# Local attention in units of two blocks: V placed by DMAs, scores in 64-row tiles, the tile loop unrolled

**Profiler page.** How to read it: one execution, slowest core, us unless ns; L and a number is a source line. 1 busy time by engine, 2 the same in 40 slices (tenths; PEclk the granted TensorE clock), 3 DMA queues, 4 the chain that set the end, 5 groups by cost and what they waited for, 6 DMA issues and landing times. The chain is left out here.

```text
span 1685.5 us, 33315 instructions
## 1 busy us (share of the span) xinstructions
PE 1504.4 (89%) x13424; PEld 923.5 (55%) x13424; DVE 843.1 (50%) x1804; ACT 774.8 (46%) x1751; POOL 432.3 (26%) x524
## 2 busy tenths in 40 slices
PE   6668888788888888785999999999999999999997
PEld 3334444344444444332666666667666676666664
DVE  2367888887888888766545114121141131411402
ACT  1448888788787888765551221112111111112110
POOL 1156555545354555530221000000000000000000
PEclk9789999999999999987899999999999999999999
DMA  9211111111111111012662102001020020100100
GB/s 349 81 63 39 52 51 52 52 51 37 39 41 51 51 52 39 29 73 77 214 224 84 42 1 76 1 14 63 1 76 1 1 76 1 58 19 1 51 1 25
DMA packets 32895, 97.30 MB, mean 58 GB/s; under 512 B 4848, under 2 KB 5616, under 8 KB 32752
## 3 DMA queue, kind: packets, MB, share of 16 engines
q1 hardware_dynamic: 27280, 81.90, 13.8%
q10 hardware_dynamic: 5472, 13.31, 2.1%
HBM read 76.32 MB, written 18.87 MB: 56 GB/s over the span
## 5 line engine op out<-in xcount | busy, mean ns | idle before, releaser
L473 ACT ACTIVATE vbd<-tbank 32x128 f32<-32x128 f32 x1024 | 274.8, 268 | 62.6 <-PE tbank L778 39.3
L1144 DVE TENSOR_TENSOR hT<-h,hT 128x512 bf16<-128x512 f32 x80 | 55.1, 697 | 464.2 <-ACT hT L1070 463.4
L1309 PE MATMUL yb<-down_hi,hT 128*128 128x512 bf16 x1024 | 238.8, 379 | 0.0
L1091 ACT ACTIVATE h<-ub 128x512 f32<-128x512 f32 x64 | 38.2, 597 | 424.2 <-PE ub L1292 424.2
L373 POOL TENSOR_SCALAR kz<-kp,headmask 128x528 f32<-128x528 f32 (+1 forms) x256 | 194.5, 780 | 0.0
L1309 PEld LDWEIGHTS yb<-down_hi,hT 128*128 128x128 bf16 x1024 | 100.2, 98 | 110.9
L1292 PE MATMUL ub<-xT_hi,up_hi 128*128 128x256 bf16 x1024 | 132.8, 273 | 9.7 <-DVE h L1209 9.7
L1292 PE MATMUL ub<-xT_lo,up_hi 128*128 128x256 bf16 x1024 | 132.7, 273 | 0.0
L1292 PE MATMUL ub<-xT_hi,up_lo 128*128 128x256 bf16 x1024 | 132.7, 273 | 0.0
L1309 PE MATMUL yb<-down_lo,hT 128*128 128x512 bf16 x512 | 121.0, 379 | 0.0
L1046 POOL TENSOR_TENSOR st<-st,neg_half 128x1 f32<-128x1 f32 x16 | 23.4, 1462 | 377.1 <-DVE st L1121 377.1
(11 more groups left out here) (207 smaller groups left out, 2533.7 us busy)
## 6 DMA issues: line engine op xcount, KB each, us to landing
x_tiles<-in_x SPq DMA_DIRECT2D x16, 512.0 KB, 4.3
ctxa<-in_ctx SPq DMA_DIRECT2D x16, 512.0 KB, 5.4
ctxc<-in_ctx SPq DMA_DIRECT2D x16, 512.0 KB, 3.7
x_scratch<-x3o ACTq DMA_DIRECT2D x16, 512.0 KB, 2.9
x_tiles<-x_scratch SPq DMA_DIRECT2D x16, 512.0 KB, 5.6
x3o<-x_scratch SPq DMA_DIRECT2D x8, 512.0 KB, 4.7
res<-x_scratch SPq DMA_DIRECT2D x8, 512.0 KB, 3.9
out<-x3o SPq DMA_DIRECT2D x8, 512.0 KB, 2.6
```

The lines of the kernel that those rows point to most:

```text
L473: act.activation(vbd[j % 2][k][r, u, :, 0:HD], vwin[r, P * k:P * k + P].rearrange("p (h d) -> p h d", d=HD), ACT.Copy).then_inc(S["vbd_rea ...
L1091: act.activation(h32[b][:], ub[:, b, :], ACT.Relu).then_inc(S["relu_done"], 1)
L1144: dve.tensor_tensor(half_[:, 1, :], h32[b][:], half_[:, 0, :], ALU.subtract).then_inc(S["hid_lo"], 1)
L1309: ins = pe.matmul(yb[:, r, HALF * h:HALF * h + HALF], hT[n % 2][:, xa, k, P * r:P * r + P], w[wa][:, k0 + k, HALF * h:HALF * h + HALF], st ...
```

**Starting point.**

- time before, median of 3 runs (lowest to highest): 1685.38 us (1685.09 to 1687.05)
- profiled execution: its own time, and its span: 1687.33 us, 1685.5 us
- PE busy: 1504.4 us, 89%
- VectorE (DVE) busy: 843.1 us, 50%
- ScalarE (ACT) busy: 774.8 us, 46%
- GpSimd (POOL) busy: 432.3 us, 26%
- instructions: 33315
- DMA packets, MB: 32895, 97.30

**Reference program.**

```python
x = x + tanh(g_xattn[0]) * xattn0(ctx, ctx, layernorm(x))    # 128x128 scores over 1024 positions
x = x + tanh(g_ffn[0]) * quantised_ffn(layernorm(x))         # 1024 -> 512 -> 1024
x = x + tanh(g_xattn[1]) * local_attention(layernorm(x), ctx)
x = x + tanh(g_ffn[1]) * routed_ffn(layernorm(x))            # 1024 -> 2048 -> 1024, layernorm

def local_attention(x, cond):
    q, k, v = Wq @ x + bq, Wk @ cond + bk, Wv @ cond + bv
    k, v = pad(k, 8, 7), pad(v, 8, 7)
    idx = arange(T)[:, None] + arange(16)[None, :]
    k_win, v_win = k[:, :, idx], v[:, :, idx]                # per head, 16 neighbours of each position
    attn = softmax(einsum('bhdt,bhdtw->bhtw', q, k_win) * 16 ** -0.5)
    return Wo @ einsum('bhtw,bhdtw->bhdt', attn, v_win) + bo
```

**Patch.** The local attention of a tile now runs in 4 units of two blocks.

- V: the projection takes ctx as the stationary operand and Wv as the moving one, so that V arrives transposed, without the bias. For a unit it gives three windows: one for each block (its positions at their own offsets), and one for the positions of both blocks that are left over, from a gathered copy of ctx that the host lays out. ScalarE copies the three out in one instruction, and 12 to 14 DMAs of the SP queue copy its pieces into the block-diagonal buffers `vown` and `vmix`. The bias of V goes into the bias of the output projection.
- Scores: K is masked into four copies instead of eight, and the matmuls use tiles of 64 rows and 32 columns, the upper 64 rows into one bank, the lower into the other.
- VectorE's reductions, subtractions, divisions and transposes take a unit at a time; ScalarE's exponentials are two for a unit. The tile of transposed probabilities has 96 columns for a head and two blocks, instead of 64 for one block.
- Rounding and normalising (`xb`, `xn2`, `qx`) move from VectorE to ScalarE. ctx comes transposed from the host, so that its transposes and their copy are gone.
- The loop over tiles is unrolled in full.

```diff
-def steps(eng, tiles, lag, step):
-    lead = lag + 2
-    for i in range(lead):
-        step(i, i % 2, i // 2)
-    with eng.Fori(lead // 2, tiles // 2 - 1) as turn:
-        for parity in range(2):
-            step(turn * 2 + parity, parity, turn)
-    for i in range(tiles - 2, tiles + lag):
+def steps(tiles, lag, step):
+    for i in range(tiles + lag):
         step(i, i % 2, i // 2)
 
...
+            ctxc = [sb(f"ctxc{p}", [P, UP]) for p in range(2)]
+            cmix = sb("cmix", [P, UNITS, P])
+            roundc, nroundc, neg_inv, pos_inv, epsc = (sb(n, [P, 1]) for n in ("roundc", "nroundc", "neg_inv", "pos_inv",
+                                                                                "epsc"))
             ctxa = [sb(f"ctxa{p}", [P, D]) for p in range(2)]
             x1 = [sb(f"x1_{p}", [P, D]) for p in range(2)]
             x2 = [sb(f"x2_{p}", [P, D]) for p in range(2)]
-            vbd = [[sb(f"vbd{p}{k}", [P, 4, HEADS, HD + 1]) for k in range(2)] for p in range(2)]
-            probs = [sb(f"probs{p}", [P, HEADS, 64]) for p in range(2)]
+            vT = [sb(f"vT{p}", [P, 3, HEADS, HD + 1]) for p in range(2)]
+            vown = [sb(f"vown{p}", [P, 2, 4, HEADS, HD + 1]) for p in range(2)]
+            vmix = [sb(f"vmix{p}", [P, 2, 4, HEADS, HD + 1]) for p in range(2)]
+            probs = [sb(f"probs{p}", [P, HEADS, MIXED]) for p in range(2)]
             kp = sb("kp", [P, UP])
-            vp = sb("vp", [P, UV])
...
+                def place_v(c, u):
+                    n, q = c * UNITS + u, u % 2
+                    arrived = S[f"v_in{q}"]
+                    sp.wait_ge(S["vT_copied"], n + 1)
+                    if n >= 2:
+                        sp.wait_ge(S["pv_done"], n - 1)
+                    for s in range(4):
+                        r = slice(SUB * s, SUB * s + SUB)
+                        if u == 0 and s == 0:
+                            sp.dma_start(vown[q][0:PAD, 0, s], nbv[:]).then_inc(arrived, 16)
+                            sp.dma_start(vown[q][PAD:SUB, 0, s], vT[q][PAD:SUB, 0]).then_inc(arrived, 16)
+                            sp.dma_start(vown[q][r, 1, s], vT[q][r, 1]).then_inc(arrived, 16)
+                        elif u == UNITS - 1 and s == 3:
+                            sp.dma_start(vown[q][r, 0, s], vT[q][r, 0]).then_inc(arrived, 16)
+                            sp.dma_start(vown[q][SUB * s:P - PAD + 1, 1, s], vT[q][SUB * s:P - PAD + 1, 1]) \
+                                .then_inc(arrived, 16)
+                            sp.dma_start(vown[q][P - PAD + 1:P, 1, s], nbv[0:PAD - 1]).then_inc(arrived, 16)
+                        else:
+                            sp.dma_start(vown[q][r, :, s], vT[q][r, 0:2]).then_inc(arrived, 16)
+                        for blk in range(2):
+                            r2 = slice(SUB * s + 16 * blk, SUB * s + 16 * blk + 16)
+                            sp.dma_start(vmix[q][r2, blk, s], vT[q][r2, 2]).then_inc(arrived, 16)
                 def step(i, p, turn):
                     (a, b, d, c, e), (A, B, DD, C, E) = tiles_of(i)
-                    if A and not (isinstance(i, int) and i == 0):
-                        if positive(a - 1):
...
+                        place_v(c, 0)
+                        place_v(c, 1)
+                    if i + 1 < T:
+                        sp.wait_ge(S["sim_done"], i + 1)
+                        sp.dma_start(ctxT[:], ctx_t[i + 1]).then_inc(ctxT_in, 16)
+                    if C:
+                        place_v(c, 2)
+                        place_v(c, 3)
+                    if C:
+                        sp.wait_ge(S["vT_done"], UNITS * (c + 1))
+                    if live(i - 1, T) and i > 1:
+                        sp.dma_start(ctxc[1 - p][:, PAD:PAD + D], ctx_in[i - 1]).then_inc(S[f"ctxc_in{1 - p}"], 16)
+                    if live(i - 2, T):
+                        sp.dma_start(cmix[:], ctx_mix[i - 2].rearrange("p (u n) -> p u n", u=UNITS)) \
+                            .then_inc(S["cmix_in"], 16)
...
                 def masks(lo, hi, name):
                     pool.tensor_tensor(spare[:], half[:], half[:], ALU.add)
-                    for h in range(HEADS):
+                    for h in range(H4):
                         pool.tensor_scalar(kz[:, h, lo:hi], kp[:, lo:hi], headmask[:, h:h + 1], 1.0, ALU.mult, ALU.mult) \
...
+                def copy_v(c, u):
+                    n, q = c * UNITS + u, u % 2
+                    act.wait_ge(S["vT_done"], n + 1)
+                    if n >= 2:
+                        act.wait_ge(S[f"v_in{q}"], v_loads(n - 2))
+                    act.activation(vT[q][:].rearrange("p w h d -> p (w h) d")[:, :, 0:HD],
+                                   tbank[:, 0:3 * P].rearrange("p (v d) -> p v d", d=HD), ACT.Copy) \
+                        .then_inc(S["vT_copied"], 1)
+                def exponential(c, u):
+                    n, q = c * UNITS + u, u % 2
+                    act.wait_ge(S["shifted_ready"], n + 1)
+                    if n >= 2:
+                        act.wait_ge(S["probsT_ready"], n - 1)
+                    for blk in range(2):
+                        o = (SPAN + 2) * blk
+                        ins = act.activation(probs[q][:, :, o:o + SPAN],
+                                             shifted[:].rearrange("p (h b) w -> p h b w", b=2)[:, :, blk, :], ACT.Exp)
+                    ins.then_inc(S["probs_ready"], 1)
...
+                        if b:
+                            act.wait_ge(S["xs_ready"], 2 * b)
+                        act.activation(xb[:], x1[1 - p][:], ACT.Identity, bias=stats[1][:, 13:14],
+                                       scale=stats[1][:, 15:16]).then_inc(S["xb_ready"], 1)
+                    if C:
+                        copy_v(c, 0)
...
+                def subtract_max(c, u):
+                    n, q = c * UNITS + u, u % 2
+                    dve.wait_ge(S["s_done"], n + 1)
+                    sj = sbank[:, :, 0:HEADS * SPAN].rearrange("p r (h w) -> p r h w", w=SPAN)
+                    dve.tensor_reduce(top[q][:], sj, AX.X, ALU.max).then_inc(oc_.sem, oc_.up())
+                    dve.wait_ge(oc_.sem, oc_.count())
+                    if n:
+                        dve.wait_ge(S["probs_ready"], n)
+                    dve.tensor_tensor(shifted[:].rearrange("p (r h) w -> p r h w", r=2), sj,
+                                      top[q][:].unsqueeze(3).broadcast_to([P, 2, HEADS, SPAN]), ALU.subtract) \
+                        .then_inc(S["shifted_ready"], 1)
+                def turn_probs(c, u):
+                    n, q = c * UNITS + u, u % 2
+                    dve.wait_ge(S["probs_ready"], n + 1)
+                    if n >= 2:
+                        dve.wait_ge(S["pv_done"], n - 1)
+                    dve.transpose(probsT[q][:].rearrange("p h k t -> p (h k t)"),
+                                  probs[q][:].rearrange("p h w -> p (h w)")).then_inc(S["probsT_ready"], 1)
+                def divide(c, u):
+                    n = c * UNITS + u
+                    dve.wait_ge(S["pv_done"], n + 1)
+                    pv = pvbank[:, 0:16 * (HD + 1)].rearrange("p (q s d) -> p q s d", q=2, s=8)
+                    dve.reciprocal(rden[:].unsqueeze(3), pv[:, :, :, HD:HD + 1]).then_inc(S["rden_ready"], 1)
+                    dve.wait_ge(S["rden_ready"], n + 1)
+                    dve.tensor_tensor(pvn[:].rearrange("p s q d -> p q s d"), pv[:, :, :, 0:HD],
+                                      rden[:].unsqueeze(3).broadcast_to([P, 2, 8, HD]), ALU.mult) \
+                        .then_inc(S["pv_read"], 1)
+                    dve.wait_ge(S["pv_read"], n + 1)
+                    if u == 0 and c >= 2:
+                        dve.wait_ge(S["o_done"], c - 1)
...
-                def scores(j, c):
-                    n = c * NB + j
-                    if j == 0:
+                def scores(c, u):
+                    n = c * UNITS + u
+                    if u == 0:
                         pe.wait_ge(S["q_copied"], c + 1)
-                        pe.wait_ge(S["kz0_ready"], HEADS * (c + 1))
-                    if j == 4:
-                        pe.wait_ge(S["kz1_ready"], HEADS * (c + 1))
-                    if positive(n - 1):
-                        pe.wait_ge(S["shifted_ready"], n - 1)
-                    pe.matmul(sbank[:, j % 2, 0:HEADS * SPAN], identb[:], band[:].rearrange("p h w -> p (h w)"),
-                              start=True, stop=False, skip_group_check=True)
-                    for u in range(4):
-                        t0 = P * j + SUB * u
-                        ins = pe.matmul(sbank[SUB * u:SUB * u + SUB, j % 2, 0:HEADS * SPAN], qsb[:, t0:t0 + SUB],
-                                        kz[:, :, t0:t0 + SPAN], start=False, stop=True, skip_group_check=True)
+                        pe.wait_ge(S["kz0_ready"], H4 * (c + 1))
+                    if u == 2:
+                        pe.wait_ge(S["kz1_ready"], H4 * (c + 1))
+                    if n:
```

(240 more changed lines are left out.)

675 lines of the change are left out of this document (217 added, 458 removed).

**After the run.** The kernel now needs 7.7% more time.

With the change the kernel takes 1816.05 us (median of 4 runs, 1805.36 to 1821.79), against 1685.24 us before: a ratio of 1.0769, 95% interval 1.0716 to 1.0822. It is slower by 131 us, where 110 us less were forecast.

The account below looks back on a forecast made before the run. VectorE was to set the pace: 32 to 33 us a tile, 34.5 with 2 us allowed for DMAs. 6 us less over fifteen tiles is 90 us, plus 20 guessed, giving 1575 us, range 1525 to 1635.

Parts of the forecast that it names:

- What the engines need: First part: with engines 84% busy as before, a tile takes 32 to 33 us instead of 40.5.
- fill, drain and the turns of the hardware loop: Outside the steady tile period: a guessed 20 us less for the whole kernel.
- ScalarE's work: First part: wide V copies replace 64 small ones, four passes come from VectorE; 34 us a tile falls to some 22.
- VectorE's: First part: four passes leave and larger instructions save starts; an estimated 27 to 28 us a tile.
- Which engine is the fullest then: First part after the change: VectorE sets the pace at 27 to 28 us a tile; PE is estimated at 26 us.
- The scores: PE, first part: 1.2 us a block, 9.6 us a tile, halves if the 64-row tiles run side by side.
- The price of an issue: SP queue, first part: 52 DMAs a tile at about 0.34 us each are 18 us, below the tile period.
- What covers it: DMAs between V copy and multiplication land some 2.9 us later; two buffers cover this in part, 2 us a tile allowed.
- The other side: SP queue: at 0.8 us an issue, 52 take 42 us a tile and pace the pipeline, about 1710 us; chance of slower 0.06.

**Why the prediction was wrong.**

The main cause of the measured outcome: the changed kernel issues 52 DMAs for V in each tile on one queue, at about 0.66 us each. With the other loads the queue has some 39 us of issue in a tile, and for 10.4 us more it stops and waits until the next windows of V have been projected and copied out. So a tile takes 49.5 us in the middle of the first part, and 48.1 us on the average of its fifteen intervals, instead of 40.5. With V moved in 8 DMAs for a tile instead of 52 (the same bytes, put into the first block of each buffer only, and every engine's work as in the change), a tile took 34.0 us on average and the kernel 1581.12 us, against 1816.05 us with the change and 1685.24 us before.

- **What the engines need: right in the sum, in part by luck.** The prediction took the engines to need 32 to 33 us a tile, and 34.5 with an allowance for the DMAs; another 20 us in all were a guess for fill, drain and the turns of the hardware loop. With V in 8 DMAs the average was 34.0 us, and the first x3o came 10 us earlier than before. But in the middle a tile then took 35.3 us. The average of 40.5 us before contains three intervals of 47 to 48 us, every second one from 301 to 526 us, beside others of about 40.6; the gain on these three alone is some 22 us more than on three others, and the average of 34.0 has it in it. That the loop's turns made them long fits the loop's two tiles an iteration, but was not tried. ScalarE's work was forecast at 22 us a tile and measured 21.6 (122.37 of 200 us, times 35.3), VectorE's at 27 to 28 and measured 29.4.
- **Which engine is the fullest then: wrong, at little cost.** Forecast was VectorE; with V in 8 DMAs it was PE, 94% busy, 33.4 us a tile instead of the estimated 26. The scores fell to a little less than half, as forecast: to 1.07 us for a unit of two blocks (433.54 to 434.61 us) from 1.2 us for one block. But multiplying by V takes 2.4 us for a unit at the full clock, 9.6 us a tile, against 0.72 us for a block before, 5.8 us a tile, and the prediction had no term for that. That the sum fitted with another engine in front is luck.
- **The price of an issue: the step that failed.** The prediction set 52 DMAs at about 0.34 us, 18 us a tile, from the one store of x3o, and called that below the period. Most pieces of V take 0.55 to 0.80 us, and an issue with its gap 0.66 us, so they are 34 us. Bytes hardly matter here: with one row for each DMA the median issue was still 0.59 to 0.63 us and the kernel took 1797.91 us. One of 128 rows took 0.62 us, in the run with 8 DMAs for a tile. The Trainium skill, DMA: Bandwidth & Descriptors, "Rules for kernel authors", says to coalesce many small transfers; the trace agrees, with an average of 34.0 us a tile for 8 DMAs against 48.1 for 52. The Trainium skill, on the same page under "Issuing engines are not separate DMA queues", calls the time to initiate a DMA usually small relative to the DMA itself; here it was not small: the 14 DMAs of one unit took 9.3 us to issue (446.7 to 456.0 us), and where PE stood waiting for a unit it began to multiply 1.2 us after the last issue had ended (407.2 and 408.4 us).
- **What covers it: the second half of the same step.** The prediction allowed 2 us for the DMAs' place between copy and multiplication. The queue stood still for 10.4 us of a tile. PE's order put the projection of unit 3 behind the multiplication of unit 2, and that of the next tile behind the last multiplication. At the turn of the tile the queue's next work so waited for its own last landing; at unit 3 it waited for PE, which had stood 4.6 us ahead of unit 0 and then had 21 us of work in front of that projection. With those two projections moved ahead, and all DMAs in place, a tile took 41.7 us on average, one stop of 3.6 us was left in it, and the kernel took 1711.71 us.
- **The clock: unforeseen, and a consequence.** After PE had waited 5.8 and 4.6 us for V, the granted clock stood at 0.50 of full speed, 1.2 GHz, and the multiplication of a unit took 4.2 us instead of 2.4. The granted clock and PE's busy time in three such stretches (length; PE's busy time comes first; the granted clock is the third number from the end):

```profile
408.40:412.60 4.20, 4.20 (x48) 3.59 (x48) 0.00 (x0) 0.00 (x0) 1.49 (x1) 0.50 0.98 317
424.60:428.80 4.20, 4.20 (x49) 3.57 (x49) 0.00 (x0) 2.50 (x3) 0.00 (x0) 0.50 0.13 29
434.60:437.00 2.40, 2.40 (x51) 2.26 (x48) 2.25 (x3) 0.00 (x0) 0.00 (x0) 1.00 0.31 95
```

  Two such units are 3.6 us of a tile. The one at the turn of the tile lies inside the second stop, and the other at the head of the work by which PE ends the first, so by these rows the low clock lengthens both. With V in 8 DMAs the clock from 400 to 600 us was 0.99. How much of the 14.1 us between 48.1 and 34.0 is the clock's alone was not tried.
- **The other side was named but priced too low.** The prediction's way to a slower kernel was an issue of 0.8 us, a queue that paces, and 1710 us, with a chance of 0.06. The mechanism is the one that came, with other sizes: an issue costs 0.66 us, and the queue has stops, which that way left out. That the kernel with the two projections moved ahead took 1711.71 us is a coincidence: its time comes from issues of 0.66 us, the other loads and a stop of 3.6 us.

**What to carry to other kernels.**

Count the DMAs that a queue must issue in a period as work of that queue, at the duration that rows show for DMAs of the same kind, and add the stops in which the queue waits for its next work, be it for what its own last DMA let through or for an engine whose order is behind. The many small placements of this kernel cost by their number and not by their bytes: merge such DMAs, or they replace the engine that they relieve as the limit. Where an engine's order makes a queue wait, move the producer of the queue's next work ahead of the consumer of its last; here that took the kernel from 1816.05 to 1711.71 us. Whether a second queue for half of the DMAs would do as well was not tried.

**What the runs showed of the hardware.**

- The time of an issue on the SP queue hardly depends on how many rows of V the DMA moves: 0.59 to 0.63 us (medians) for one row, 0.59 us for 16 rows of shared positions, 0.63 us for 32 rows of own positions, and 0.62 and 0.66 us for 128 rows (with V in 8 and in 36 DMAs for a tile). More bytes do not lengthen it: with the change the wide loads on the same queue took 0.42 to 0.58 us, and the store of x3o on ScalarE's queue took 0.33 us. Why V's pieces take longer than these was not tried.
- Multiplying by V in groups of one 136-column and two 68-column matmuls for a head takes 2.4 us for 48 records (two for each matmul), 50 ns each. Before, two 68-column matmuls for a head took 0.72 us for 32 records, 22 ns each, both at the full clock. Counted by columns, records times their columns, this is 0.55 against 0.33 ns, so the wider matmuls explain only a part of it. What does the rest was not tried.
